# Delta rule in a fused block: weights of values asked for earlier, outputs scaled at the iteration's end, z gated ahead of triangles

**Profile.** The page is one execution under the profiler, slowest core; times in us unless marked ns, Lnnn a source line. Parts: engine busy times, 40 slices in busy tenths (PEclk is TensorE's granted clock), DMA queues, the critical chain, the costliest instruction groups (busy, mean ns, idle before and its releaser), DMA issues. The chain is left out here.

```text
span 3178.0 us, 61670 instructions
## 1 busy us (share of the span) xinstructions
PE 2831.8 (89%) x17732; PEld 1826.7 (57%) x17732; DVE 2198.5 (69%) x5582; ACT 1399.1 (44%) x4007; POOL 1760.1 (55%) x4461
## 2 busy tenths in 40 slices
PE   4399999999999999999999999999828968999988
PEld 3266666666666666666666666666615534444345
DVE  4477878878788788878778888788573146666421
ACT  2245555555454554555555555555311102556611
POOL 1577777777777777777777777777302033330000
PEclk8699999999999999999999999999958978999989
DMA  2122122121221222121221211211020033211000
GB/s 65 29 57 59 38 63 54 43 62 44 55 57 48 51 52 56 41 60 54 50 60 39 63 54 44 62 44 47 10 68 32 0 97 91 76 54 39 2 1 26
DMA packets 265907, 154.80 MB, mean 49 GB/s; under 512 B 219488, under 2 KB 238944, under 8 KB 264672
## 3 DMA queue, kind: packets, MB, share of 16 engines
q1 hardware_dynamic: 264384, 149.60, 17.9%
q10 hardware_dynamic: 1152, 0.69, 0.1%
HBM read 116.52 MB, written 33.29 MB: 47 GB/s over the span
## 5 line engine op out<-in xcount | busy, mean ns | idle before, releaser
L885 POOL TENSOR_TENSOR gd_tmp<-gd_W,gd_dg 128x60 f32<-128x60 f32 (+24 forms) x1984 | 550.9, 278 | 309.2 <-DMA gd_dg<-lt_blocks 157.3
L888 POOL TENSOR_TENSOR gd_W<-gd_W,gd_tmp 128x60 f32<-128x60 f32 (+24 forms) x1984 | 565.7, 285 | 157.6 <-POOL gd_tmp L885 1.7
L481 PE MATMUL bank<-xnT,gd_wvz 128*128 128x512 f32 x1024 | 483.4, 595 | 19.0 <-DMA gd_wvz<-in_w_vz 16.0
L924 DVE SCALAR_TENSOR_TENSOR gd_cvv<-bank,gd_cw,gd_cvv 128x511 f32<-128x511 f32 (+2 forms) x384 | 284.6, 741 | 67.4 <-ACT gd_cvv L730 65.0
L924 DVE SCALAR_TENSOR_TENSOR gd_kq<-bank,gd_cw,gd_kq 128x511 f32<-128x511 f32 (+2 forms) x384 | 287.2, 748 | 36.0 <-ACT gd_kq L725 25.2
L469 PE MATMUL bank<-xnT,gd_wkq 128*128 128x512 f32 x512 | 251.2, 620 | 58.3 <-DVE gd_zs L947 33.6
L481 PEld LDWEIGHTS bank<-xnT,gd_wvz 128*128 128x128 f32 x1024 | 184.9, 191 | 153.2 <-issue 142.6
L1836 DVE TENSOR_REDUCE at_mx<-bank 128x1 f32<-128x512 f32 (+3 forms) x352 | 208.6, 637 | 79.9 <-PE bank L1612 69.2
L518 PE MATMUL bank<-gd_wo,gd_gated 128*128 128x256 f32 x1040 | 258.4, 382 | 1.7 <-DVE x L1010 0.9
L1711 ACT ACTIVATE at_prob<-bank 128x512 f32<-128x512 f32 x320 | 180.1, 596 | 111.5 <-PE bank L1628 61.0
L796 ACT ACTIVATE gd_qss<-bank,gd_gt 128x128 f32<-128x128 f32 x384 | 120.3, 364 | 233.9 <-PE bank L599 233.9
(11 more groups left out here) (211 smaller groups left out, 6136.3 us busy)
## 6 DMA issues: line engine op xcount, KB each, us to landing
gd_gm<-decay_rows SPq DMA_DIRECT2D x64, 512.0 KB, 3.7
gd_dg<-lt_blocks SPq DMA_DIRECT2D x256, 128.0 KB, 2.7
q_parts<-at_parts SPq DMA_DIRECT2D x24, 384.0 KB, 3.4
at_qp<-q_parts SPq DMA_DIRECT2D x8, 1152.0 KB
gd_wvz<-in_w_vz SPq DMA_DIRECT2D x16, 512.0 KB, 4.4
lt_blocks<-gd_Nt SPq DMA_DIRECT2D x256, 32.0 KB, 1.7
xt_blocks<-gd_W SPq DMA_DIRECT2D x256, 32.0 KB, 2.0
gd_XTa<-xt_blocks SPq DMA_DIRECT2D x256, 32.0 KB, 2.1
```

Of the source, the lines that this page charges most:

```text
L481: last = nc.tensor.matmul(PJ[m % 2][:], wvz[:, c, m * D:(m + 1) * D], xnT[:, c, b * T:(b + 1) * T], start=(c == 0), stop=(c == CK - 1))
L885: nc.gpsimd.tensor_tensor(part, W[:, 0:rows, s:s + 1].broadcast_to((P, rows, cols)), dg[:, s:s + 1, s + 1:].broadcast_to((P, rows, cols)), ...
L888: last = nc.gpsimd.tensor_tensor(W[:, 0:rows, s + 1:], W[:, 0:rows, s + 1:], part, ALU.add)
L924: return nc.vector.scalar_tensor_tensor(dst[:, s:], bank[:, 0:T - s], cw[b][:, n, k:k + 1], dst[:, s:], ALU.mult, ALU.add)
```

**Starting point.**

| | before |
|---|---|
| median of 3 runs | 3188.3 us (3185.08 to 3195.68) |
| profiled execution | 3179.76 us |
| its span in the profile | 3178.0 us |
| TensorE (PE) busy | 2831.8 us, 89% |
| VectorE (DVE) busy | 2198.5 us, 69% |
| ScalarE (ACT) busy | 1399.1 us, 44% |
| GpSimd (POOL) busy | 1760.1 us, 55% |
| idle before the substitution's products, line 885 | 309.2 us, most of it (157.3 us) for the blocks' transfer |

**Reference program.**

```python
q = _l2norm(qkv_c[..., :QD].reshape(Bq, Tq, NK, DK))
k = _l2norm(qkv_c[..., QD:2 * QD].reshape(Bq, Tq, NK, DK))
v = qkv_c[..., 2 * QD:].reshape(Bq, Tq, NK, P, DV)
...
def step(S, inp):
    q_t, k_t, v_t, b_t, d_t = inp
    Sk = jnp.einsum('bhi,bhipj->bhpj', k_t, S)
    dv = b_t[..., None] * (v_t - Sk)
    upd = jnp.einsum('bhi,bhpj->bhipj', k_t, dv)
    S = S * d_t[:, :, None, :, None] + upd
    o = jnp.einsum('bhi,bhipj->bhpj', q_t, S)
    return (S, o)
...
rms = jax.lax.rsqrt(jnp.mean(out * out, axis=-1, keepdims=True) + EPS_RMS)
out = out * rms * norm_w
out = out.reshape(Bq, Tq, VD) * jax.nn.silu(z)
y = jnp.einsum('btd,cd->btc', out, W_out)
```

**Patch.** SyncE asks for the next head's output weights and value weights ahead of `inverses_out` in iteration b == 2, not at its end. `level_xt` computes two 32x32 blocks of each unit by a product each, in two column groups, in place of one product of 64x64, and its two readers take them where they now lie. GpSimd scales outputs at the end of an iteration's program and, at the start, between the first two substitutions. VectorE gates z's first half ahead of `attend(keys, 0)`, and does `attend(keys, 1)` last.

```diff
--- before.py
+++ after.py
@@ -366,10 +366,6 @@
 
             return None if final and b + 1 >= B else after(hk, b, 1)
 
-        def odd(a):
-
-            return a.rearrange("p (n two b) -> p n two b", two=2, b=BLK)[:, :, 1, :]
-
         def units(a, n=P):
             return a.rearrange("p (u t) -> p u t", t=n)
 
@@ -446,17 +442,17 @@
                     sp.dma_start(wkq[:], ins["w_kq"][bass.ds(hk + 1, 1)].rearrange("a p h n -> p (a h) n")).then_inc(kq_loaded, 16)
                 if not final:
                     decay_rows(*after(hk, b, AHEAD + 1))
+                if b == 2 and not final:
+                    sp.wait_ge(wo_ready, hk + 1)
+                    sp.dma_start(wo_raw[:], ins["w_out"][bass.ds(hk + 1, 1)].rearrange("a p n -> p (a n)")).then_inc(wo_loaded, 16)
+                    sp.wait_ge(vz_proj, (it + 2) * 4)
+                    sp.dma_start(wvz[:], ins["w_vz"][bass.ds(hk + 1, 1)].rearrange("a p h n -> p (a h) n")).then_inc(vz_loaded, 16)
                 inverse = inverse_of(hk, b, final)
                 if inverse is not None:
                     inverses_out(*inverse)
                 if keys is not None:
                     blocks_out(*keys)
                     blocks_in(*keys)
-                if b == 2 and not final:
-                    sp.wait_ge(wo_ready, hk + 1)
-                    sp.dma_start(wo_raw[:], ins["w_out"][bass.ds(hk + 1, 1)].rearrange("a p n -> p (a n)")).then_inc(wo_loaded, 16)
-                    sp.wait_ge(vz_proj, (it + 2) * 4)
-                    sp.dma_start(wvz[:], ins["w_vz"][bass.ds(hk + 1, 1)].rearrange("a p h n -> p (a h) n")).then_inc(vz_loaded, 16)
             iterations(sp, body)
 
         @block.tensor
@@ -563,7 +559,10 @@
                     pe.wait_ge(inits, INITS)
                     pe.wait_ge(t1_act, it + 1)
                     for u in range(U):
-                        last = nc.tensor.matmul(XTB[HALF:P, u * HALF:(u + 1) * HALF], T1[:, u, :], odd(XA[:, u, :]), start=True, stop=True)
+                        for n in (1, 0):
+                            here, right = slice(2 * n * BLK, (2 * n + 1) * BLK), slice((2 * n + 1) * BLK, (2 * n + 2) * BLK)
+                            last = nc.tensor.matmul(XTB[here, u * BLK:(u + 1) * BLK], T1[:, u, (1 - n) * BLK:(2 - n) * BLK], XA[:, u, right],
+                                                    start=True, stop=True)
                     last.then_inc(xt_ready, 1)
 
                 def level_t2(g):
@@ -813,7 +812,7 @@
                 act.wait_ge(nk_ready, it + 1)
                 store_values(0)
                 act.wait_ge(xt_ready, it + 1)
-                nc.scalar.activation(XTa[b % 2][HALF:3 * BLK, :, 3 * BLK:P], units(XTB[HALF:3 * BLK], HALF)[:, :, BLK:HALF], ACT.Copy).then_inc(xt_act, 1)
+                nc.scalar.activation(XTa[b % 2][HALF:3 * BLK, :, 3 * BLK:P], units(XTB[HALF:3 * BLK, 0:U * BLK], BLK), ACT.Copy).then_inc(xt_act, 1)
                 store_values(1)
                 act.wait_ge(t2_ready, it * 2 + 2)
                 nc.scalar.activation(group(T2, 1)[HALF:P], units(TWO[1][HALF:P, 0:GU * HALF], HALF), ACT.Copy).then_inc(t2_stored[1], 1)
@@ -897,13 +896,13 @@
             for b in range(AHEAD):
                 mask_decays(0, b)
                 root_norms(0, b)
-            for b in range(2):
-                substitute(0, b)
+            substitute(0, 0)
+            scale_outputs(0)
+            substitute(0, 1)
 
             def body(hk, b, final):
                 it = number(hk, b)
                 keys = keys_of(hk, b, final)
-                scale_outputs(it)
                 if b == 1:
                     pool.wait_ge(wo_loaded, hk * 16 + 16)
                     pool.wait_ge(y_ready, it * 2)
@@ -914,8 +913,8 @@
                     substitute(*inverse_of(hk, b, final))
                 if keys is not None:
                     root_norms(*keys)
+                scale_outputs(it + 1)
             iterations(pool, body)
-            scale_outputs(ITERS)
 
         @block.vector
         def _(dve):
@@ -1102,7 +1101,7 @@
                 nc.vector.tensor_copy(X[BLK:HALF, :, 0:BLK], units(X21B[BLK:HALF, 0:U * BLK], BLK)).then_inc(x21_stored, 1)
                 taps_of_keys(3, 4)
                 dve.wait_ge(xt_ready, it + 1)
-                nc.vector.tensor_copy(XA[0:BLK, :, BLK:HALF], units(XTB[3 * BLK:P], HALF)[:, :, 0:BLK]).then_inc(xt_dve, 1)
+                nc.vector.tensor_copy(XA[0:BLK, :, BLK:HALF], units(XTB[0:BLK, 0:U * BLK], BLK)).then_inc(xt_dve, 1)
                 dve.wait_ge(t2_ready, it * 2 + 1)
                 nc.vector.tensor_copy(group(T2, 0)[HALF:P], units(TWO[0][HALF:P, 0:GU * HALF], HALF)).then_inc(t2_stored[0], 1)
                 taps_of_keys(5)
@@ -1139,16 +1138,16 @@
                 taps_of_values(3, 4)
                 right_side(3)
                 taps_of_values(5)
+                if values is not None:
+                    gate_z(*values, 0)
                 if keys is not None:
                     attend(keys, 0)
-                if values is not None:
-                    gate_z(*values, 0)
                 output(3)
-                if keys is not None:
-                    attend(keys, 1)
                 if values is not None:
                     gate_z(*values, 1)
                 add_y(it, before, 1)
+                if keys is not None:
+                    attend(keys, 1)
             iterations(dve, body)
             mean_squares(ITERS, B - 1)
             for e in range(HH):
```

**Forecast.** The prediction took the loop of substitutions and transfers, 33.9 us a turn, as the limit: -2 (TensorE closing up on GpSimd) - 2 (last iterations) + 1.6 (start), about -3 us, giving 3185 us, range 3150 to 3195.

**Outcome.** New time over old: 0.9916, so faster.

The kernel takes 3163.16 us (3160.17 to 3165.73, 4 runs) against 3189.02 us before (4 runs): ratio 0.9916, 95% interval 0.9897 to 0.9936, some 26 us faster. The profiled execution has a span of 3158.4 us, against 3178.0 us. PE is busy for 2793.6 us, 38 us less than before; the other engines' busy times are within 7 us of before.

A forecast was written before the change was run, and what follows sets the result against it.

The forecast's parts named there:

- The loop of substitutions and transfers: Substitution, sending out, blocks out and back, next substitution: 33.9 us a turn, untouched by the change, so little of TensorE's gain counts.
- The value weights, 15 us off TensorE's waits: TensorE's wait for the value weights, 13.5 us in the stretch read, should wholly go: 15 us over 64 iterations.
- `level_xt`, 0.45 us an iteration: Products that turn the inverse, 1.15 us, take 0.45 us less as 32-column products: 29 us of TensorE's time over 64 iterations.
- z, up to 37 us off TensorE's waits: TensorE's wait for the gated z, 32.3 us in the stretch read, should mostly go: 37 us over 64 iterations.
- The start, about 1.6 us worse: The 21.31 us wait for scaled outputs goes, but the second inverse's substitution starts about 1.6 us later behind the scaling.
- The last two iterations, 2 us better: At the end, with no substitution left, the two last iterations give some 2 us more.
- The rival on the slower side: 512 KB of value weights delay the inverse's transfer 1 us a head group: 16 us more, 3204 us; slower overall 0.13.
- The rival on the faster side: If the loop of transfers has unseen slack, up to 80 us come off; faster by over 0.3% overall 0.34.
- TensorE's 81 us: TensorE's time saved over 64 iterations: 37 for gated z, 15 for value weights, 29 for the inverse-turning products.

**Why the prediction was right in its range and wrong in its sum.**

The main cause of the gain is two of the four edits. The products of `level_xt` as 32-column blocks in two column groups bring 12 us when they are the only edit (ratio 0.9963), and asking for the weights earlier brings 11 us alone (0.9966); the two together, without the others, ran at 0.9930, 23 us less, and the whole change at 0.9916, 26 us less. Gating z earlier (0.9998 alone) and scaling the first outputs earlier (1.0007) are each worth nothing that can be measured.

The forecast was 3185 us, 3 us less than before; the time was 3163 us. It lies in the range only because the range reached down to 3150 us, far below the sum; the sum itself missed nearly the whole gain. Step by step:

- **The loop of substitutions and transfers keeps TensorE's gain from counting. This is the step that failed.** The forecast took the loop's turns of 33.9 us, equal on average to TensorE's iterations and never seen to wait for TensorE, as the limit of both. When the next triangle's blocks were sent out earlier on top of the change, so that the loop was some 3 us shorter, GpSimd had 3.0 us of slack a turn and the iteration stayed at 32.50 us. With the `level_xt` edit alone 12 us came off, where this step would let through under 5 us. The step rested on equal averages and on a few rows; but TensorE's list of waits before the change, from 300 to 2200 us, holds no wait for the scaled outputs and none for the inverse, and GpSimd's list has 42 waits, 71.2 us, for VectorE's mean squares. The one thing that TensorE waited for behind the loop was the transfer of the value weights, issued 9 us after the inverse's once a head, 13.5 us of waiting, and this is what the change took away. Why the loop turned faster with TensorE, 132.9 us a head in place of 135.0, though its blocks were still the last to arrive, is not settled: from the inverse's transfer to the next substitution it took 11.4 us on average before and 11.0 us after, and no run isolates why.
- **The value weights, 15 us off TensorE's waits: right.** 11 us were measured with that edit alone.
- **`level_xt`, 0.45 us an iteration, 29 us of TensorE's time: right mechanism, mis-sized.** The span from `level_x21` to the transposes behind it went from 1.67 to 1.01 us, and 0.27 us came back further on, mostly as a new idle time of 0.24 us before `level_x12`, which now starts 0.10 us after VectorE's copy of T2 ends, where it started 0.31 us after it before. There VectorE is the one waited for. That leaves 0.38 us in three iterations of four, 18 us; with what the changes of heads gave back, 12 us were measured.
- **z, up to 37 us off TensorE's waits: true of the waits inside heads, and worth nothing.** Of the 32.3 us counted, 14 us stood at changes of heads, where TensorE is idle as long in every kernel. With z's order alone the 0.42 us ahead of the second projection of keys became 0.73 us ahead of `level_x21`, and the time did not move (0.9998). Between the last output's product and `level_x21` lie 6.43 us in the kernel before, in the changed one, and with z's order alone or `level_xt` alone: that is VectorE's unbroken work from the output's copy to the copy of T1, which z's order permutes and doesn't shorten. The forecast expected no gain from z either, but by the loop's pace, which was the wrong reason.
- **The start, about 1.6 us worse: right way, mis-sized.** The 21.3 us wait for scaled outputs became one for the second inverse, 22.9 us on VectorE and 27.2 us on TensorE behind it. The second substitution starts 2.0 us later, but the first iteration takes 64.5 us with the whole change and 65.5 us with this edit alone, in place of 60.2 us. The time with the edit alone, 1.0007 (0.9987 to 1.0027), is too coarse to show 1.6 or 5 us.
- **The last two iterations, 2 us better: wrong way.** Counted from one iteration's `level_t1` to the next one's, the three steps up to the last iteration, 29.4, 30.1 and 31.8 us before, became 29.7, 30.5 and 35.0 us, and there the loop does bind: inside these iterations TensorE waited 0.86, 3.46 and 0.27 us for scaled outputs, against 1.66 us in all before.
- **The rival on the slower side, 16 us more by the 512 KB of weights: not seen.** They are asked for 3.5 us ahead of the inverse, and its issue took 2.53 us as before.
- **The rival on the faster side, up to 80 us less if the loop has slack: its condition held, its size did not.** The loop had slack and 26 us came off. Most of the rest of TensorE's 81 us was taken by VectorE, which works without a break between the places where the two meet: the waits for z moved, and of the 29 us of `level_xt` 12 us arrived.

The Trainium skill's page "TensorEngine Tiling (Array Packing)", section Key Properties, says that different tiles can load weights and multiply in parallel. The traces agree in kind: 32 records of 32 columns, alternating between two groups, take about 0.6 us where 16 records of 64 columns in one group take 1.15 us.

**What to carry to other kernels.**

Before a wait is counted as gain, follow both engines from the event that releases it to the next place where they meet. If the other engine works without a break over that whole stretch, a new order of its work only moves the wait; work taken off behind the meeting point counts, but only as far as the next one lets it: here 0.66 us came off and 0.38 us stayed. Two loops with the same average period are not one limit: look for the wait between them. Here the only one inside heads was for a single transfer that was queued behind the other loop, and asking for it earlier brought 11 us.

**What the runs showed of the hardware.**

At each change of heads, where the programs branch back, TensorE is idle for 1.9 to 2.6 us. What follows it has two lengths. Two such places of the changed kernel, each just ahead of and in the eight products of line 465; the columns are the stretch, its length, the busy times of TensorE (products, then weight loads), VectorE, ScalarE and GpSimd, the granted clock, and the share and GB/s of the DMA engines:

```profile
1223.49:1226.22 2.73, 0.61 (x5) 0.42 (x4) 2.08 (x6) 1.53 (x7) 2.10 (x9) 1.00 0.03 9
1226.22:1229.85 3.63, 3.63 (x8) 1.44 (x9) 1.77 (x7) 0.69 (x1) 3.32 (x7) 1.00 0.15 25
1355.61:1358.61 3.00, 0.61 (x6) 0.42 (x4) 2.35 (x7) 1.53 (x7) 2.29 (x10) 0.98 0.01 3
1358.61:1363.85 5.24, 5.24 (x8) 2.07 (x9) 1.49 (x6) 0.69 (x1) 4.93 (x7) 0.69 0.26 42
```

After an idle time of 2.12 us the eight products took 3.63 us, all at the full clock (2.4 GHz). After one of 2.39 us they took 5.24 us, at 0.69 granted on average, so for part of them at the lower level, 1.2 GHz. The length of the idle time alone doesn't decide it: in the same profile 1.95 us were followed by the slow form and 2.59 us by the fast one:

```profile
559.12 5.39 PE L465 MATMUL bank<-xnT,gd_wkq 128*128 128x512 f32 x8 [1.95 <-DVE gd_zs L946]
1492.80 3.70 PE L465 MATMUL bank<-xnT,gd_wkq 128*128 128x512 f32 x8 [2.59 <-issue]
```

Both forms occur in one execution: the slow form, 1.7 us longer, in 3 of 14 changes of heads in the profile of before, 9 of 14 after, 7 of 14 with `level_xt` alone and with the two paying edits, 5 with z's order alone, and 4 with the weights' place alone. By this count `level_xt` alone gives back 4 x 1.7 = 7 us, about as much as is missing between the 18 us inside its heads and the 12 us measured. But these are single profiles, one for each kernel, and whether the shorter iteration or chance decides which form comes stays open.

The Trainium skill's page "Runtime: NRT & Kernel Launch", section Instruction fetch mechanics, says that a taken branch can force a fetch of the target before the engine goes on. Here that fits the idle time of up to 2.6 us on TensorE that stands ahead of line 465 at the changes of heads; no run tells the fetch from another cause.
